# Second cross-attention: five gathered tiles, four score banks, a bias as two row products, and another order on VectorE

## The diff under test

The tile buffers of the gather become five. The four score tiles of a batch get a bank each (0, 1, 6, 7). The bias row is split once into a high and a low fp32r row, and each half of the output begins with two products of one row by 512 columns, in place of two f32 products of 256 columns. On VectorE one more tile of the next batch is combined before the first residual half, the last tile and the statistics come between the two halves, and the norm of the next batch right after the second. The load of the dense weights waits for the last `combine` in place of the last output, and ScalarE's high parts of the router and of the first two weight blocks move ahead of the end of the attention.

```diff
...
-XG0, XG, YS, CG = 4, 4, 3, 3
+XG0, XG, YS, CG, CG0 = 4, 4, 3, 3, 5
...
+        onesr = sb("onesr", [1, P], F32R)
...
-        yg0 = sb("yg0", [P, CG, TOP0, DIM], F32, a1)
+        yg0 = sb("yg0", [P, CG0, TOP0, DIM], F32, a1)
+        bias2 = sb("bias2", [1, 2, 2, DIM], F32R, a1)
...
+        def router_split(act):
+            act.wait_ge(moe.rload, 16 + 32)
+            nc.scalar.activation(rwhl[:, :, 0:E1], rraw[:, :, 0:E1], ACT.Copy).then_inc(moe.rhi, 1)
+
+        def weights_hi(act, e):
+            act.wait_ge(moe.wload[e % 2], 16 * (e // 2 + 1))
...
+            nc.scalar.activation(wh[:, e % 2], wraw[:, e % 2], ACT.Copy).then_inc(moe.whi, 1)
...
-            act.wait_ge(m.rload, 16 + 32)
-            nc.scalar.activation(rwhl[:, :, 0:E1], rraw[:, :, 0:E1], ACT.Copy).then_inc(m.rhi, 1)
-            weights_hi(0)
             logits_copy(0)
             x_high(act, 2)
-            weights_hi(1)
...
-            sp.wait_ge(A["o"], TILES)
+            sp.wait_ge(r1["ca"], TILES)
             load(0)
             load(1)
...
+        S_BANKS = (0, 1, 6, 7)
...
             def scores(b):
                 pe.wait_ge(A["a"], 2 * b + 2)
                 pe.wait_ge(A[f"ctx_t{b % 2}"], 16 * (b // 2 + 1))
+                if b:
+                    pe.wait_ge(A["p"], 4 * b)
+                    pe.wait_ge(A["prod"], 2 * b)
                 for j in range(TPB):
-                    if 4 * b + j >= 2:
-                        pe.wait_ge(A["p"], 4 * b + j - 1)
                     for c in range(CH):
-                        mm = pe.matmul(bank[j % 2][:, :], aenc[:, c, j * P:(j + 1) * P], craw[:, b % 2, c, :],
+                        mm = pe.matmul(bank[S_BANKS[j]][:, :], aenc[:, c, j * P:(j + 1) * P], craw[:, b % 2, c, :],
                                        start=(c == 0), stop=(c == CH - 1))
                     mm.then_inc(A["sim"], 1)
...
             def attended(b):
                 pe.wait_ge(A[f"ctx{b % 2}"], 16 * (b // 2 + 1))
-                if b:
-                    pe.wait_ge(A["prod"], 2 * b)
...
             def output(b):
                 pe.wait_ge(A["w14"], b + 1)
                 for half in range(2):
-                    for g, feats in enumerate((None, enc, hq, prod)):
-                        if g >= 2 and half == 0:
-                            pe.wait_ge(A["hqs" if g == 2 else "prod"], 2 * b + 2)
+                    for part in range(2):
+                        pe.matmul(bank[4 + half][:, :], onesr[0:1, :], bias2[0:1, part].rearrange("p a d -> p (a d)"),
+                                  start=(part == 0), stop=False, skip_group_check=True)
+                    for g, feats in enumerate((enc, hq, prod)):
+                        if g and half == 0:
+                            pe.wait_ge(A["hqs" if g == 1 else "prod"], 2 * b + 2)
                         for j in (half, half + 2):
                             o = bank[4 + half][:, (j // 2) * DIM:(j // 2 + 1) * DIM]
-                            if g == 0:
-                                pe.matmul(o, ones[0:1, :], bqv[0:1, :], start=(j == half), stop=False,
-                                          skip_group_check=True)
-                                continue
                             for c in range(CH):
-                                w = wqv[:, CH * (g - 1) + c, :] if g > 1 else w14[:, c, :]
+                                w = wqv[:, CH * g + c, :] if g else w14[:, c, :]
                                 mm = pe.matmul(o, feats[:, c, j * P:(j + 1) * P], w, start=False,
-                                               stop=(g == 3 and c == CH - 1), skip_group_check=True)
+                                               stop=(g == 2 and c == CH - 1), skip_group_check=True)
                     mm.then_inc(A["o"], 2)
 
             pe.wait_ge(A["wq"], 16)
-            pe.wait_ge(A["par"], 64)
+            pe.wait_ge(A["bl"], 1)
...
             def softmax(b):
                 for j in range(TPB):
                     act.wait_ge(A["nm"], 4 * b + j + 1)
-                    nc.scalar.activation(prob1[:, j, :], bank[j % 2][:, :], ACT.Exp, bias=nm1[:, j:j + 1],
+                    nc.scalar.activation(prob1[:, j, :], bank[S_BANKS[j]][:, :], ACT.Exp, bias=nm1[:, j:j + 1],
                                          accum_out=den1[:, j:j + 1]).then_inc(A["p"], 1)
...
             act.wait_ge(A["par"], 64)
+            act.wait_ge(s_made, 3)
+            nc.scalar.activation(onesr[:, :], ones[0:1, :], ACT.Copy)
+            nc.scalar.activation(bias2[0:1, 0], bqv[0:1, :].unsqueeze(1).broadcast_to([1, 2, DIM]), ACT.Copy).then_inc(A["bh"], 1)
             for b in range(BATCH):
                 encoder(b)
...
                 if b == BATCH - 1:
                     x_high(act, 0)
                     x_high(act, 1)
+                    router_split(act)
+                    weights_hi(act, 0)
+                    weights_hi(act, 1)
...
         def vector_a1(dve):
             def combine(t):
-                dve.wait_ge(r1_yg[t % CG], 16 * TOP0 * (t // CG + 1))
+                dve.wait_ge(r1_yg[t % CG0], 16 * TOP0 * (t // CG0 + 1))
                 for k in range(TOP0):
                     if k:
                         dve.wait_ge(r1["w"], (TOP0 - 1) * t + k)
-                    nc.vector.scalar_tensor_tensor(out=x[:, t, :], in0=yg0[:, t % CG, k, :], scalar=w8[:, t, k:k + 1],
+                    nc.vector.scalar_tensor_tensor(out=x[:, t, :], in0=yg0[:, t % CG0, k, :], scalar=w8[:, t, k:k + 1],
                                                    in1=x[:, t, :], op0=ALU.mult,
...
             dve.wait_ge(A["par"], 64)
+            dve.wait_ge(A["bh"], 1)
+            nc.vector.tensor_tensor(bias2[0:1, 1], bqv[0:1, :].unsqueeze(1).broadcast_to([1, 2, DIM]), f32(bias2[0:1, 0]),
+                                    ALU.subtract).then_inc(A["bl"], 1)
             for t in range(TPB):
                 combine(t)
+            stats_after_combine(0)
+            ln_norm(dve, 2, 0, A["xn"])
             for b in range(BATCH):
                 more = b + 1 < BATCH
-                stats_after_combine(b)
-                ln_norm(dve, 2, b, A["xn"])
                 row_terms(b)
                 if b:
                     dve.wait_ge(A["x"], 4 * b)
@@ -2063,24 +2074,26 @@
                     ln_norm(dve, 3, b - 1, moe.xn)
                 if more:
                     combine(TPB * (b + 1) + 1)
+                    combine(TPB * (b + 1) + 2)
                 else:
...
                 residual(b, 0)
                 if more:
-                    combine(TPB * (b + 1) + 2)
+                    combine(TPB * (b + 1) + 3)
+                    stats_after_combine(b + 1)
                 residual(b, 1)
                 if more:
-                    combine(TPB * (b + 1) + 3)
+                    ln_norm(dve, 2, b + 1, A["xn"])
...
         def pool_a1(pool):
             def gathers(t):
-                if t >= CG:
-                    pool.wait_ge(r1["ca"], t - CG + 1)
+                if t >= CG0:
+                    pool.wait_ge(r1["ca"], t - CG0 + 1)
                 for k in range(TOP0):
                     nc.gpsimd.indirect_dma_start(
-                        out=yg0[:, t % CG, k, :], out_offset=None, in_=y_rows0,
-                        in_offset=bass.IndirectOffsetOnAxis(ap=slot0[:, t, k:k + 1], axis=0)).then_inc(r1_yg[t % CG], 16)
+                        out=yg0[:, t % CG0, k, :], out_offset=None, in_=y_rows0,
+                        in_offset=bass.IndirectOffsetOnAxis(ap=slot0[:, t, k:k + 1], axis=0)).then_inc(r1_yg[t % CG0], 16)
...
```

More of the change, by code:

```diff
@@ L339, in gated_xattn_moe_kernel @@
         r1_yst = [sem(f"r1_y_stored{i}_") for i in range(YS)]
-        r1_yg = [sem(f"r1_y_gathered{i}_") for i in range(CG)]
+        r1_yg = [sem(f"r1_y_gathered{i}_") for i in range(CG0)]
         xn_rows = nc.dram_tensor("xn_rows", [TOKENS, DIM], F32, kind="Internal").ap()
@@ L1434, in moe1_tensor @@
             routed_down(BLOCKS1 - 1, was)
+        def router_split(act):
[3 more added lines that the diff above has]
+            act.wait_ge(moe.wload[e % 2], 16 * (e // 2 + 1))
+            if e >= 2:
+                act.wait_ge(moe.y, Y1 + 4 * (e - 1))
+            nc.scalar.activation(wh[:, e % 2], wraw[:, e % 2], ACT.Copy).then_inc(moe.whi, 1)
         def moe1_scalar(act):
             m = moe
[L1439 to L1443, removed]
             def logits_copy(b):
@@ L1497, in moe1_scalar @@
                 if v in (6, 10):
-                    weights_hi(v // 4 + 1)
+                    weights_hi(act, v // 4 + 1)
             for j in range(BLOCKS1):
@@ L1606, in combine @@
                         if k == 0:
-                            dve.wait_ge(r1_yg[t % CG], 16 * TOP0 * len(range(t % CG, TILES, CG)) + 16 * TOP1 * (t // CG + 1))
+                            dve.wait_ge(r1_yg[t % CG], 16 * TOP0 * len(range(t % CG, TILES, CG0)) + 16 * TOP1 * (t // CG + 1))
                         else:
@@ L1986, in maxima @@
```

(2 more changed lines are left out.)

## The program it belongs to

```python
x = x + tanh(g_ffn[0]) * L0_ffn(layernorm(x))          # 8 of 32 experts and a shared one
x = x + tanh(g_xattn[1]) * L1_xattn(layernorm(x), ctx, ctx)
x = x + tanh(g_ffn[1]) * L1_ffn(layernorm(x))          # 2 of 8 experts and shared ones
...
def _L1_xattn_ref(encoder_hc, decoder_hq, w_sim, b_sim, W_qv, b_qv):
    w1, w2, w3 = (w_sim[:d], w_sim[d:2 * d], w_sim[2 * d:])
    Sim = (encoder_hc @ w1)[:, :, None] + (decoder_hq @ w2)[:, None, :] + jnp.einsum('bid,bjd->bij', encoder_hc * w3, decoder_hq) + b_sim[0]
    A = jax.nn.softmax(Sim, axis=2)
    hq_hat = jnp.einsum('bij,bjd->bid', A, decoder_hq)
    Batt = jax.nn.softmax(jnp.max(Sim, axis=2), axis=1)
    hc_bar = jnp.einsum('bi,bid->bd', Batt, encoder_hc)[:, None, :]
    hc_hat = jnp.broadcast_to(hc_bar, encoder_hc.shape)
    feats = jnp.concatenate([encoder_hc, hq_hat, encoder_hc * hq_hat, encoder_hc * hc_hat], axis=-1)
    hcq = feats @ W_qv + b_qv
    return hcq
```

## Baseline

| | before |
|---|---|
| median of 3 runs | 1198.5 us (1197.8 to 1210.55) |
| profiled execution, its own time | 1204.42 us |
| span of the profile | 1202.6 us |
| granted TensorE clock, mean | 0.872 |
| PE busy | 913.1 us (76%) |
| DVE (VectorE) busy | 634.9 us (53%) |
| ACT (ScalarE) busy | 449.7 us (37%) |
| POOL (GpSimd) busy | 547.7 us (46%) |

### Profiler output for the unedited kernel

The page is one execution under the profiler, slowest core; times in us unless marked ns, Lnnn a source line. Parts: engine busy times, 40 slices in busy tenths (PEclk is TensorE's granted clock), DMA queues, the critical chain, the costliest instruction groups (busy, mean ns, idle before and its releaser), DMA issues.

```text
span 1202.6 us, 18372 instructions
## 1 busy us (share of the span) xinstructions
PE 913.1 (76%) x5494; PEld 707.2 (59%) x5494; DVE 634.9 (53%) x1542; ACT 449.7 (37%) x940; POOL 547.7 (46%) x620
## 2 busy tenths in 40 slices
PE   3568888849879999999897028595778996999920
PEld 2457777746447777777675015362536785788810
DVE  6669999976634443323221334655634479233322
ACT  5558889944423333333333012213032321122200
POOL 7155656553135555555441776566201232333245
PEclk9679999979659999999988558787878999899965
DMA  8840000019115455455755734242102100222233
GB/s 245 205 86 2 0 0 0 1 54 384 68 39 154 143 146 151 144 144 150 238 117 153 264 96 123 66 123 70 40 1 84 40 1 1 78 85 87 77 96 131
DMA packets 65642, 122.88 MB, mean 102 GB/s; under 512 B 10176, under 2 KB 41408, under 8 KB 65440
## 3 DMA queue, kind: packets, MB, share of 16 engines
q1 hardware_dynamic: 48336, 74.84, 19.2%
q0 software_dynamic: 17232, 47.08, 14.9%
HBM read 80.59 MB, written 32.37 MB: 94 GB/s over the span
## 4 chain that ended last, share of the span: by engine, by line
PE 54%; DVE 20%; issue 7%; POOL 6%; DMA 5%; ACT 5%; SPq 2%; DVEq 0%; POOLq 0%; ACTq 0%
PE bank L885 13%; PE bank L1369 6%; PE bank L1890 4%; DVE ptl L610 4%; POOL yg L2081 3%; PE bank L1824 3%; PE bank L864 3%; PE bank L874 3%; PE bank L1390 3%; DVE rhid L1148 3%; DVE nmax L602 2%; ACT rsil L988 2%; PE bank L1872 2%; PE bank L1307 2%; PE bank L420 2%
## 5 line engine op out<-in xcount | busy, mean ns | idle before, releaser
L1220 POOL DMA_INDIRECT xg<-xn_rows,rowid x160 | 151.8, 949 | 172.9 <-PE bank L874 107.5
L885 PE MATMUL bank<-wres,xgt 128*128 x640 | 175.0, 397 | 9.5 <-DVE rhid L1148 3.1
L2081 POOL DMA_INDIRECT yg<-y_rows,slot x128 | 124.5, 973 | 71.3 <-issue 36.6
L885 PEld LDWEIGHTS bank<-wres,xgt 128*128 128x128 f32 x640 | 111.0, 193 | 49.3 <-issue 40.5
L1141 DVE COPY xgt<-bank 128x512 f32<-128x512 f32 x80 | 55.4, 692 | 147.6 <-PE bank L874 114.8
L538 ACT ACTIVATE prob<-bank,nmax 128x256 f32<-128x256 f32 x256 | 111.7, 511 | 6.6 <-DVE nmax L602 6.6
L420 PE MATMUL bank<-consts,prob 128*128 128x128 f32 x512 | 84.3, 290 | 33.9 <-DVE ptl L610 31.7
L602 DVE TENSOR_REDUCE nmax<-bank 128x2 f32<-128x512 f32 x128 | 87.8, 687 | 16.8 <-PE bank L407 16.3
L528 ACT ACTIVATE pth<-bank 128x512 f16<-128x512 f32 x128 | 80.2, 626 | 33.2 <-PE bank L420 33.1
L610 DVE TENSOR_TENSOR ptl<-bank,pth 128x512 f16<-128x512 f32 x128 | 87.4, 683 | 1.0 <-ACT pth L528 0.8
L906 PE MATMUL bank<-wres,rhidt 128*128 x320 | 83.3, 383 | 5.1 <-ACT rhidt L994 5.1
(11 more groups left out here) (262 smaller groups left out, 1970.3 us busy)
## 6 DMA issues: line engine op xcount, KB each, us to landing
y_rows<-yb SPq DMA_DIRECT2D x80, 256.0 KB
kst<-khl SPq DMA_DIRECT2D x32, 224.0 KB, 5.5
wres<-in_w SPq DMA_DIRECT2D x2, 3072.0 KB, 17.3
wres<-in_w SPq DMA_DIRECT2D x1, 6144.0 KB, 34.6
wres<-in_w SPq DMA_DIRECT2D x4, 1536.0 KB, 14.3
y_rows<-yb SPq DMA_DIRECT2D x39, 128.0 KB
xn_rows<-xn SPq DMA_DIRECT2D x8, 512.0 KB, 4.9
xg<-xn_rows,rowid POOLq DMA_INDIRECT x199, 3.0
```

Of the source, the lines that this page charges most:

```text
L885: mm = pe.matmul(bank[2 + i % 2][:, s * DIM:(s + 1) * DIM], xgt0[:, i % 2, s, c, :], w[:, c], start=(c == 0), stop=(c == CH - 1), skip_gro ...
L1220: nc.gpsimd.indirect_dma_start(out=xg0[:, i % XG0, s, :], out_offset=None, in_=xn_rows0, in_offset=bass.IndirectOffsetOnAxis(ap=rowid0[:, ...
L2081: nc.gpsimd.indirect_dma_start(out=yg0[:, t % CG, k, :], out_offset=None, in_=y_rows0, in_offset=bass.IndirectOffsetOnAxis(ap=slot0[:, t, ...
```

## A guess before measuring

TensorE was taken to bound the attention stretch, idling between batches for VectorE. Savings of 20 us at the boundaries, 6 from the bias and 5.5 from the early load sum to 31.5, so 1167 us, range 1159 to 1177.

## Timing with the edit

New time over old: 0.9819, so faster.

| | before | after |
|---|---|---|
| median | 1200.26 us (10 runs, 1195.53 to 1210.55) | 1182.57 us (10 runs, 1173.54 to 1192.34) |
| ratio | | 0.9819, interval 0.9776 to 0.9863 |
| profiled execution, its own time | 1204.42 us | 1173.97 us |
| span of the profile | 1202.6 us | 1172.2 us |
| granted TensorE clock, mean | 0.872 | 0.884 |

The medians differ by 17.7 us; the ratio, which leaves out the changed kernel's slow run of 1192.34 us (over 1.5% above its fastest), makes it about 21.7 us.

A forecast was written before the change was run, and what follows sets the result against it.

The forecast's parts named there:

- VectorE's order: At three batch boundaries, VectorE does the additions while TensorE is still in its output: 6.4 us each, some 20 in all.
- the shorter bias: In each batch's output, four fp32r products of 512 columns replace the old bias: 1.5 us saved, 6 over four batches.
- the early load: At the attention's end, loading dense weights after the last addition hides 6.8 us; about 2.3 remains, 1 may return: 5.5.
- TensorE's own part of a batch: Ahead of the output: the forecast kept the earlier kernel's time, with weights by the bar ready at 795.18.
- The forecast of 19.7 us: Second batch boundary: weights by the bar ready at 795.18, next transposes near 814.9 in place of 821.28.
- the forecast of 31.5: Whole saving in us: 20 at the batch boundaries, 6 from the bias, 5.5 at the start of the dense part.
- The 6.4 us forecast for each boundary: Between batches, the next transposes start near 814.9 in place of 821.28, at each of three boundaries, slightly more at the first.
- the path to slower: GpSimd's gathers between two roots: at 2.2 us each, four tiles take 70 us, time about 1212 us; slower 0.02.
- the four score banks: In the scores: they give nothing, as no row shows scores waiting for an exponential.

## Afterwards

### Why the prediction was wrong in size, and right in kind

The prediction was 1167 us: 20 us from VectorE's order at three batch boundaries, 6 from the shorter bias in four batches, 5.5 from the early load. The kernel became 17.7 us faster in the median, ratio 0.9819 (0.9776 to 0.9863), 1182.57 us. Two steps failed: TensorE's own part of a batch was taken as unchanged, and the shorter bias was counted where VectorE sets the end.

**The largest part of the gain that the runs show is VectorE's order.** A batch has two parts on the chain: from its transposes to the weights by the bar, the output weights with the batch's mean multiplied in (mostly TensorE), and from there to the next batch's transposes. Rows of the kernel before, second batch: transposes, transposed probabilities, weights by the bar; the next transposes start at 821.28.

```profile
766.39 1.98 PE bank L1813 x8
...
782.74 1.10 PE bank L1836 x8
...
794.25 0.89 DVE w L2024 x2
```

Before, the second part took 26.16, 26.14 and 26.05 us; after, 19.19, 19.72 and 19.59 in one traced execution and 18.48, 19.74 and 19.58 in another: 19.9 and 20.6 us saved over three boundaries. The forecast of 19.7 us from the weights by the bar to the next transposes (814.9 - 795.18) was right to 0.1 us at the second and third boundary and within 1.2 at the first. With VectorE's order of before put back into the changed kernel, the second part was 23.7, 25.3 and 23.6 in the one execution traced: 14 to 15 of the 20 us are the order's, and the rest stays without it. By the times the order is worth less: with it put back the ratio to the kernel before was 0.9908 (0.9871 to 0.9945) against 0.9819, so about half of the measured gain, 10 us, or 4 us by the medians (1186.57 against 1182.57). The traced execution of that run, 1198.37 us, was one of its longer ones.

**The main cause of the miss is TensorE's clock in the first part**, which the prediction took as unchanged. Before, it took 29.0, 28.8 and 28.6 us. In one execution of the changed kernel it took 28.1, 27.9 and 28.4, in another 32.0, 32.5 and 31.7, above all because there TensorE ran the transposed probabilities and the products with the context behind them at a granted clock of 0.50 (1.2 GHz; eight transposes in 1.97 us, "slow probabilities") where the first had 1.00 (2.4 GHz; 1.09 us, "quick"). In the second batch 3.1 of the 4.6 us between the two lie in this stretch, the others in the transposes and scores ahead of it. So the second execution gives back 9.9 us: 20.6 - 9.9 + 1.0 (last batch) + 5.3 (start of the dense part) = 17.0 us between the traces of before and of this execution, near the 17.7 of the medians; the other execution saves 19.9 + 2.0 + 1.5 + 5.3 = 28.7, and for such executions the forecast of 31.5 is short by little. That the first sum comes so near is in part luck: the spans of these two executions differ by 20.7, 3.7 of it outside this stretch. The clock is the cause and not a companion: with products that nobody reads in TensorE's waits, and nothing taken out, the granted clock was 0.92 to 1.00 over each batch, where the two executions had 0.84 to 0.87 and 0.79 to 0.82; the first part took 26.9, 25.6 and 25.6, all periods were 45.2 to 45.4, and the time was 1163.18 us, ratio 0.9668 (0.9596 to 0.974). The Trainium skill, page "TensorE: Matmul & The Clock Gate", section "HAM oscillation — how this bites in real kernels", describes a kernel that falls back to the slow clock in every turn of its loop because TensorE waits for a DMA in each. These runs agree, though the waits here are for VectorE and ScalarE: the mean granted clock is 0.81 in a batch before and up to 1.00 with the waits filled.

**Why the same clock loss hurts more after the change.** Before, the output was on the chain too, and half-rate time there counted as much as in the probabilities. In a second execution of the kernel before, a batch with partly slow probabilities had a first part of 29.9 us and a second of 24.5, the next two 28.3 and 26.0, 28.5 and 26.0; the periods were 54.41, 54.34 and 54.45. Rows of the kernel before, first execution, second batch, the two halves of its output; the columns are the stretch, its length, busy time of PE, PEld, DVE, ACT and POOL with instructions, then the granted TensorE clock, DMA share and GB/s:

```profile
795.18:805.01 9.83, 9.83 (x29) 7.37 (x29) 5.66 (x13) 0.00 (x0) 5.50 (x6) 0.65 0.31 92
805.01:811.45 6.44, 6.44 (x29) 5.07 (x28) 4.68 (x10) 0.00 (x0) 4.87 (x5) 1.00 0.35 102
```

The first half ran at 0.65, 3.4 us longer than the second. After the change the output is hidden behind VectorE's additions at the second and third boundary (second part 19.7 and 19.6 in both executions), so a quick output gives nothing there, while slow probabilities cost 3 to 5 us in the first part. At the first boundary, where VectorE has one norm less to write, the quicker output gave 0.7 back (18.48 against 19.19). With VectorE's old order a batch with slow probabilities got 1.6 us back in its output.

**The bias was counted twice.** The 6.4 us forecast for each boundary ran from the weights by the bar to the next transposes, and VectorE sets that part alone, but for the first boundary; what the output takes inside it, the bias with it, no longer counts. So of the 1.5 us in each of the first three batches, 4.5 in all, at most 0.5 was there. With the f32 bias products put back, the second batch, with quick probabilities, took 47.62 us, against 47.63, and the first boundary 19.72, against 19.19. The last batch, whose output is on the chain, gains 0.8 us beside an execution with equally slow probabilities. These 4 to 4.5 us and the 9.9 of the clock are what the sum of 31.5 had too much for an execution with slow probabilities.

**The early load was sized well on these traces, for mixed reasons:** 41.8 to 36.5 us from the last output to the dense part's first additions, 5.3 where 5.5 was forecast. With the load put back behind the output it was 39.7, so 3.3 is the wait itself; of the other 2.1, 1.5 is that the first twelve dense products took 4.56 us before, at a granted clock of 0.63, and 3.06 in that run, at 1.00. The time alone, ratio 0.9842 (0.9773 to 0.991), does not tell that run from the changed kernel.

**The rest stood.** GpSimd's gathers, the path to slower, did not delay a root: at the second boundary the statistics end at 799.94 and the root starts at 800.75, with only VectorE's mean and variance and a short GpSimd step between, at (125.4 + 38.1) / 128 = 1.28 us a gather. What the four score banks and the five tile buffers do alone was not run; the scores took 9.0 to 9.8 us before and 8.8 to 10.2 after, and 7.15 at full clock.

**What stays open:** why the same program runs the transposed probabilities in 1.09 us in one execution and in 1.97 in another. The times, 5 of 14 at 1171 to 1177 us and the others at 1180 and above, would fit the two kinds that were traced, but only traced executions show theirs. The typical execution with VectorE's old order, 1183 to 1187 us, was not traced either, so how the gain divides between the order and the rest is known only from the times.

### What to carry to other kernels

When work moves off the path of one engine, ask which losses of another engine were hidden or paid beside it: here the saved time was as computed, but TensorE's half-rate time, where it falls into the part ahead of VectorE's, is no longer paid back in the output behind it. Price a saving once for each stretch, by the engine that will set its end after the change. And where the profile shows a granted clock under 1.0 in a stretch with waits of some microseconds, the size of a gain read from one execution is uncertain by what that clock costs; filling the waits is a quick way to see how much that is.

### What the hardware showed that was not expected

- The same program, with the same instructions, had eight transposes of 128 columns in 1.09 us or in 1.97 us at the same place, at a granted clock of 1.00 or 0.50, and kept the one or the other for all four batches (one execution each). With the load put back behind the output all four batches had 1.97; with the f32 bias products put back it changed from 1.09 to 1.97 after two batches.
- Added work made the kernel faster: 20 f32 products of 256 columns around each of three batches and ten in the last, whose results nobody reads, took the attention from 187.2 or 198.9 us to 175.1, and the mean granted clock of the span from 0.876 or 0.884 to 0.895.
